# Gated cross-attention and FFN block on eight cores: attention queues reordered, two row sums moved to ScalarE

## The chip, the cores and the metric

One Trainium2 chip. The kernel runs on all 8 cores as one program, each core on one of the 8 sequences (128 tokens, 512 channels), without talking to the others. The metric is the device time in microseconds of the slowest core, in comparisons between runs of both kernels on the same chip.

## The reference

Each core computes, in fp32,

```
x   = x + tanh(g_xattn) * Attn(LN(x), ctx) @ Wo      # 32 query heads, 8 key/value heads, head size 16
x   = x + tanh(g_ffn)   * FFN(LN(x))
FFN(h) = LN( relu(h @ up)^2 @ down + ((h @ fc1) @ expert * r) @ fc2 ) * gamma + beta
r      = sum of the two largest of h @ gate          # per token
```

`Attn` is a softmax attention over the 128 context tokens with scale 1/4; four query heads share a key/value head.

## The kernel before

Every engine has its own queue, written out by hand, and the queues meet only in semaphores (`wait_ge` before an instruction, `then_inc` behind it). So the order of the work is the order of the calls in the blocks of each engine; nothing is scheduled.

The attention is worked in four blocks j = 0..3. A block holds two key/value heads (`par` = 0, 1) and their eight query heads. The steps of a block, with the function names that the queues call:

- TensorE projects the queries (`project_q`) and transposes them (`transpose_q`); ScalarE or VectorE copies the result to `qst` (`stack_queries`). The queries are split in a high and a low fp32r part (`query_high`, `query_low`).
- TensorE computes the scores once with the queries as rows (`scores(j, n)`, two halves, in `s_bank`); VectorE takes their maxima (`maxima`) and writes the negated maxima, split in two parts, into `q_split` (`negate_high`, `negate_low`). TensorE transposes these (`transpose_max`) into an `a_bank`, and they are copied below the stacked queries (`take_max`), so that the next product has the maximum already subtracted.
- TensorE computes the scores a second time, transposed (`scores_t(j, par)`, in `t_bank[par]`); ScalarE takes the exponential (`exponentials(j, par)`, `probs`). There are only two such banks, so `scores_t(j, par)` waits for the exponential of (j-1, par).
- TensorE multiplies with the values and a column of ones (`weigh_values(j)`, four column tiles of 32, in `o_bank[j % 2]`); the result is copied (`take_sums(j)`, to `sums`), transposed back (`transpose_sums`), divided by the sum (`head_outputs(j)` on VectorE: reciprocal and product, to `o_sb`), transposed (`transpose_out`) and copied (`take_out(j)`, to `oT`).
- `add_out(j, n)` on TensorE adds block j's share of the output product to half n of the channels, in `s_bank[n]`. Before that the rows of `wo_sb[:, j]` are centred: `sum_wo(j)` writes the negated row sum to `wo_mean[:, j, 0]`, `centre(j)` makes 512 * w + that sum.

Behind the last `add_out` come four small matmuls in column tiles with `wo_mean` (L880, called the mean matmuls here), then the FFN: projections `expand` and `project_first` (L899, L889) from `x2T`, which VectorE builds in `add_x`, later `contract_down` and `contract_fc2` (L917, L909). ScalarE and VectorE split the FFN weights in high and low parts meanwhile. The last steps are a layer norm on VectorE and the store.

Lines of the steps that the prediction speaks of: exponentials L304, `take_max` L300, `take_sums` L308 (ScalarE) and L497 (VectorE), `take_out` L312 and L505, `sum_wo` L510, `centre` L316 and L515, `head_outputs` L490 and L491, `transpose_max` L747, `scores_t` L755, `weigh_values` L768, `transpose_sums` L777, `transpose_out` L783, `add_out` L795.

Of the kernel before, what the change touches and what calls it, by code (L numbers as in the profile page):

```python
# [20 lines left out]
P = 128  # L21
D = 512
# [28 lines left out]
def flamingo_block(nc, x, keys, gates, wv, wq, wo, up, small, affine, down, out):  # L51
    stack = ExitStack()
    with stack:  # L53
        def sb(name, shape, dt=FP32):
            return stack.enter_context(nc.sbuf_tensor(name, shape, dt))
# [49 lines left out]
        sums = wq_sb[:, 0:2].rearrange("p j k c -> p (j k c)").rearrange("p (j q) -> p j q", j=BLOCKS)  # L105
        o_sb = sb("o_sb", [P, BLOCKS, 4, 2, HD])
        oT = sb("oT", [P, BLOCKS, P])
        wo_mean = sb("wo_mean", [P, KT, MEAN])


# [170 lines left out]
        def _(act):  # L281
# [58 lines left out]
            def square_high(u):  # L340
                act.wait_ge(relu_ready, u + 1)
                nc.scalar.activation(h_split(0, squares[u]), relu[:, squares[u], :], ACT.Square).then_inc(h_high, 1)

            def take_values():

                act.wait_ge(v_full, 1)
                act.wait_ge(tanh_ready, 1)
                nc.scalar.activation(v_ones[:, :, 0:HD], v_bank[:, 0:KVD].rearrange("p (h d) -> p h d", h=KV), ACT.Copy,
                                     scale=tgates[:, 0:1]).then_inc(v_ready, 1)

            query_high(0)
            act.wait_ge(sel_ready, 1)
            act.wait_ge(kT_full, 1)
            for par in range(PAR):
                nc.scalar.activation(kz[0:STACK, 0:2, par, :], tokens_of(s_bank[0], 2)[0:STACK], ACT.Copy,
                                     scale=own_rows[0:STACK, par:par + 1]).then_inc(kz_act, 1)
            query_high(2)
            stack_queries(1)
            act.wait_ge(gates_in, 16)
            nc.scalar.activation(tgates[:, :], gates_sb[:, :], ACT.Tanh).then_inc(tanh_ready, 1)  # L360
            query_high(3)
            stack_queries(2)
            take_max(0)
# [5 lines left out]
            exponentials(1, 0)  # L369
            exponentials(1, 1)  # L370
            take_max(2)
            take_sums(0)
            take_sums(1)
            exponentials(2, 0)
            take_max(3)
            exponentials(2, 1)
            take_out(0)
            exponentials(3, 0)
            exponentials(3, 1)
            centre(3)  # L380
            take_sums(3)
            take_out(2)
            take_out(3)
            for n in range(2):
# [37 lines left out]
        def _(dve):  # L422
# [80 lines left out]
            def take_out(j):  # L503
                dve.wait_ge(oT_full, j + 1)
                nc.vector.tensor_copy(oT[:, j, :], o_bank[j % 2][:, 0:P]).then_inc(oT_ready[j], 1)  # L505

            def sum_wo(j):

                dve.wait_ge(wo_in[j // per_wo], 16)
                nc.vector.tensor_reduce(out=wo_mean[:, j, 0:1], in_=wo_sb[:, j], axis=AX.X, op=ALU.add,  # L510
                                        negate=True).then_inc(wo_summed[j], 1)
# [33 lines left out]
            def square_low(u):  # L545
# [10 lines left out]
            dve.wait_ge(k_high, 1)  # L556
            nc.vector.tensor_tensor(k_split[:, :, 1, :], blocks_of(k_bank), k_split[:, :, 0, :].bitcast(FP32),
                                    ALU.subtract).then_inc(k_low, 1)
            stack_queries(0)
            dve.wait_ge(kT_full, 2)  # L560
            for par in range(PAR):
                nc.vector.tensor_scalar(kz[0:STACK, 2:4, par, :], tokens_of(s_bank[1], 2)[0:STACK],
                                        own_rows[0:STACK, par:par + 1], None, ALU.mult).then_inc(kz_dve, 1)

            query_high(1)
            query_low(1)
            maxima(0, 0)
# [8 lines left out]
            negate_low(1)  # L576
            maxima(2, 0)
            maxima(2, 1)
            dve.wait_ge(pool_const, 4)
            sum_wo(1)  # L580
            negate_high(2)
            negate_low(2)
            maxima(3, 0)
            maxima(3, 1)
            centre(1)
            negate_high(3)
            negate_low(3)
            sum_wo(0)
            head_outputs(0)
            head_outputs(1)  # L590
            sum_wo(3)
            take_out(1)
            centre(0)
            sum_wo(2)
            take_sums(2)
            centre(2)
            head_outputs(2)
            head_outputs(3)

            def add_x(n):  # L600
                ks = slice(2 * n, 2 * n + 2)
# [68 lines left out]
        def _(pe):  # L670
# [114 lines left out]

            def add_out(j, n):

                opens, closes = j == (0, 1)[n], j == BLOCKS - 1
                if opens:
                    pe.wait_ge(s_done, 2 * (BLOCKS - 1) + n + 1)  # L790
                pe.wait_ge(wo_centred[j], 1)
                pe.wait_ge(oT_ready[j], 1)
                for i in range(2):
                    k = 2 * n + i
                    last = nc.tensor.matmul(s_bank[n][:, i * P:(i + 1) * P], wo_sb[:, j, k * P:(k + 1) * P], oT[:, j, :],  # L795
                                            start=(opens and i == 0), stop=(closes and i == 1))
                if closes:
                    last.then_inc(attended, 1)
# [50 lines left out]
            transpose_max(2)  # L849
            weigh_values(0)  # L850
            weigh_values(1)
            scores_t(2, 0)
            transpose_sums(0)
            transpose_max(3)
            transpose_sums(1)
            scores_t(2, 1)
            transpose_out(0)
            scores_t(3, 0)
            transpose_out(1)
            scores_t(3, 1)  # L860
            weigh_values(2)
            add_out(1, 1)
            weigh_values(3)
            transpose_sums(2)
            add_out(0, 0)
            transpose_sums(3)
            add_out(0, 1)
            transpose_out(2)
            add_out(1, 0)
            transpose_out(3)  # L870
            add_out(2, 0)
            add_out(3, 0)
            add_out(2, 1)
            add_out(3, 1)

            for k in range(KT):
                rows = slice(k * MEAN, (k + 1) * MEAN)
# [119 lines left out]
```

## Time and profile before

| | us |
|---|---|
| median of 3 runs | 54.13 |
| lowest, highest | 53.90, 54.63 |
| the profiled execution's own time | 53.86 |
| its span, first to last instruction (core 5, the slowest) | 52.1 |
| spans of the 8 cores | 51.4 to 52.1 |

The profile is of one execution, on its slowest core; its times count from the start of the span. Engines: PE is TensorE's matmul, PEld its weight load, DVE VectorE, ACT ScalarE. Each line of the timeline has the start, the time that it took (of several in a row: from the first start to the last end), the engine, the source line and the operation; in brackets the idle time before it and who ended it. An fp32 matmul shows as two passes, so that a call of two matmuls has x4. The ends of matmuls are modelled, so their distances are best read from start to start. A digit of the slices is the busy share in tenths of one of 40 equal parts of the span.

### The profile page before, as it was taken

The page shows a single profiled execution, that of the slowest core. Times are in us where ns is not written, and L with a number is a line of the kernel's source. Part 1 is how long each engine was busy: PE and PEld are TensorE (multiplying, and loading weights), DVE is VectorE, ACT ScalarE, POOL GpSimd, SP SyncE. Part 2 cuts the span into 40 slices and gives each one's busy share as a digit, 9 for nine tenths or more (in the row PEclk, how much of TensorE's full clock was granted, in tenths as well). Part 3 has the DMA queues.
Part 4 walks back from the last instruction along what each step waited for, and adds up shares of the span by engine and source line. Part 5 has one row for each costly group of instructions (what it writes and reads, how often), then busy time and mean ns, then how long its engine had stood idle before and what let it go on. Part 6 is the DMA issues. An engine that isn't in the chain of part 4 may idle for free.

```text
span 52.1 us, 965 instructions; the slowest of 8 cores (51.4 to 52.1 us)
## 1 busy us (share of the span) xinstructions
PE 45.0 (86%) x338; PEld 37.2 (71%) x338; DVE 37.3 (72%) x95; ACT 28.1 (54%) x60; POOL 2.7 (5%) x12
## 2 busy tenths in 40 slices
PE   4998879999999999999999999999999999990000
PEld 3665657799999855625989799999999788750000
DVE  0899301999999997997527989849999995008910
ACT  4500230066789999995259996649997920000000
POOL 4800400000000000000000000000000000000400
PEclk9999999999999999999999999999999999999999
DMA  0698989997989999999999997400000000000031
GB/s 0 153 312 83 192 274 331 348 247 198 335 233 341 292 263 317 343 318 390 330 327 349 311 346 277 157 25 0 0 6 0 0 0 13 0 0 0 0 135 67
DMA packets 3317, 9.52 MB, mean 183 GB/s; under 512 B 496, under 2 KB 752, under 8 KB 3184
## 3 DMA queue, kind: packets, MB, share of 16 engines
q1 hardware_dynamic: 3312, 9.46, 61.1%
q8 instruction: 3, 0.05, 0.4%
q14 instruction: 2, 0.02, 0.1%
HBM read 9.19 MB, written 0.26 MB: 182 GB/s over the span
## 4 chain that ended last, share of the span: by engine, by line
issue 82%; DVE 8%; POOL 2%; POOLq 1%; DVEq 1%
DVE ident_r L432 2%; DVE kz L439 2%; DVE stats L446 1%; DVE xc L449 1%; POOLq L53 1%; POOL rstd L274 1%; DVE probs L665 1%; DVEq L53 1%; POOL ident L266 1%; POOL ident L264 0%; DVE mv L447 0%; DVE own_rows L436 0%; DVE vare L450 0%; POOLq L266 0%; POOLq L273 0%
## 5 line engine op out<-in xcount | busy, mean ns | idle before, releaser
L917 PE MATMUL s_bank<-down_split,qst 128*128 128x512 f32 x24 | 6.0, 398 | 0.0
L467 DVE TENSOR_REDUCE mx<-s_bank 128x4 f32<-128x512 f32 x8 | 5.2, 684 | 0.1
L537 DVE TENSOR_TENSOR down_split<-down_sb,down_split 128x512 fp32r<-128x512 f32 x8 | 5.2, 685 | 0.0
L917 PEld LDWEIGHTS s_bank<-down_split,qst 128*128 128x128 f32 x24 | 4.4, 188 | 1.0
L675 PE MATMUL t_bank<-const-bfloat16-1.0 128*128 128x256 bf16 x23 | 4.4, 369 | 0.8 <-PEq L993 0.8
L702 PE MATMUL o_bank<-wq_sb,xT 128*128 128x128 f32 x32 | 4.5, 285 | 0.3 <-ACT xT L284 0.3
L304 ACT ACTIVATE probs<-t_bank 128x512 f32<-128x512 f32 x8 | 4.7, 600 | 0.0
L795 PE MATMUL s_bank<-oT,wo_sb 128*128 128x128 f32 x32 | 4.6, 283 | 0.0
L334 ACT ACTIVATE down_split<-down_sb 128x512 fp32r<-128x512 f32 x8 | 4.6, 622 | 0.0
L795 PEld LDWEIGHTS s_bank<-oT,wo_sb 128*128 128x128 f32 x32 | 4.0, 191 | 0.6 <-issue 0.4
L675 PEld LDWEIGHTS t_bank<-const-bfloat16-1.0 128*128 128x128 bf16 x23 | 2.9, 131 | 1.8 <-issue 0.7
L702 PEld LDWEIGHTS o_bank<-wq_sb,xT 128*128 128x128 f32 x32 | 3.9, 191 | 0.5 <-ACT xT L284 0.5
L899 PE MATMUL t_bank<-x2T,up_sb 128*128 128x128 f32 x32 | 4.0, 278 | 0.0
L899 PEld LDWEIGHTS t_bank<-x2T,up_sb 128*128 128x128 f32 x32 | 3.7, 191 | 0.2 <-issue 0.2
L755 PE MATMUL t_bank<-qst,kz 128*128 128x512 f32 x8 | 3.7, 465 | 0.2
L733 PE MATMUL s_bank<-kz,qst 96*128 96x256 f32 x16 | 3.4, 307 | 0.0
L654 DVE BATCH_NORM_STATS2 stats<-s_bank 128x6 f32<-128x512 f32 x1 | 0.7, 699 | 3.1 <-PE s_bank L917 3.1
L277 POOL TENSOR_TENSOR rstd<-vare,mhalf 128x1 f32<-128x1 f32 x1 | 0.6, 552 | 42.3 <-DVE vare L656 42.3
L510 DVE TENSOR_REDUCE wo_mean<-wo_sb 128x1 f32<-128x512 f32 x4 | 2.7, 676 | 0.0
L290 ACT ACTIVATE q_split<-o_bank,rstd 128x256 fp32r<-128x256 f32 x3 | 1.4, 474 | 2.2 <-PE o_bank L702 2.2
L733 PEld LDWEIGHTS s_bank<-kz,qst 96*128 96x128 f32 x16 | 2.5, 190 | 0.1
L461 DVE SCALAR_TENSOR_TENSOR q_split<-o_bank,rstd,q_split 128x128 fp32r<-128x128 f32 x4 | 1.4, 346 | 1.6 <-ACT q_split L290 1.6
(117 smaller groups left out, 89.2 us busy)
## 6 DMA issues: line engine op xcount, KB each, us to landing
up_sb<-up SPq DMA_DIRECT2D x4, 512.0 KB, 16.7
down_sb<-down SPq DMA_DIRECT2D x4, 512.0 KB, 20.4
small_sb<-small SPq DMA_DIRECT2D x1, 1296.0 KB, 14.8
wq_sb<-wq SPq DMA_DIRECT2D x4, 256.0 KB, 6.4
wo_sb<-wo SPq DMA_DIRECT2D x2, 512.0 KB, 9.8
keys_sb<-keys SPq DMA_DIRECT2D x2, 256.0 KB, 6.0
affine_sb<-affine SPq DMA_DIRECT2D x1, 512.0 KB, 21.9
x_sb<-x SPq DMA_DIRECT2D x1, 256.0 KB, 2.6
```

What stands on the lines that cost most here:

```text
L304: nc.scalar.activation(probs[:, j, par, :], t_bank[par][:, :], ACT.Exp, scale=SCALE).then_inc(t_done, 1)
L334: nc.scalar.activation(down_split[:, 0, m], down_sb[:, m], ACT.Copy).then_inc(down_high[m], 1)
L467: nc.vector.reduce_max(mx[:, j, 4 * n:4 * n + 4], s_bank[n][:, :].rearrange("p (n k) -> p n k", n=4), AX.X).then_inc(s_done, 1)
L510: nc.vector.tensor_reduce(out=wo_mean[:, j, 0:1], in_=wo_sb[:, j], axis=AX.X, op=ALU.add, negate=True).then_inc(wo_summed[j], 1)
L537: nc.vector.tensor_tensor(down_split[:, 1, m], down_sb[:, m], down_split[:, 0, m].bitcast(FP32), ALU.subtract).then_inc(down_low[m], 1)
L675: nc.tensor.matmul(b[:, 0:2 * P], ones[:, 0:P], ones, start=True, stop=True)
L702: last = nc.tensor.matmul(q_bank(j), xT[:, k, :], wq_sb[:, j, k, :], start=(k == 0), stop=(k == KT - 1))
L733: last = nc.tensor.matmul(s_bank[n][:, g * PAR * P:(g + 1) * PAR * P], qst[0:STACK, j, 2 * n + g, :], kz[0:STACK, j].rearrange("p a t -> p ...
L755: nc.tensor.matmul(t_bank[par][:, :], kz[:, j, par, :], stacked(j), start=True, stop=True).then_inc(t_full, 1)
L795: last = nc.tensor.matmul(s_bank[n][:, i * P:(i + 1) * P], wo_sb[:, j, k * P:(k + 1) * P], oT[:, j, :], start=(opens and i == 0), stop=(cl ...
L899: last = nc.tensor.matmul(h_bank(u)[:, i * P:(i + 1) * P], up_sb[:, u, k, i * P:(i + 1) * P], x2T[:, k, :], start=(i + k == 0), stop=(i == ...
L917: last = nc.tensor.matmul(s_bank[0][:, :], h_split(part, slice(m, m + 1))[:, 0, :], down_split[:, w, m, :], start=(m + part + w == 0), sto ...
```

## The change

TensorE, ScalarE and VectorE get another order in the attention; no operation of TensorE is added or taken away. `take_sums(0)`, `take_out(0)`, `take_max(3)`, `take_sums(3)` and `centre(3)` go from ScalarE to VectorE. `take_sums(2)`, `centre(1)`, `centre(2)` and `stack_queries(0)` go from VectorE to ScalarE. The row sums `sum_wo(0)` and `sum_wo(3)` go to ScalarE, as a copy with scale -1 into a new tile `wo_copy` whose running sum over the row is written to `wo_mean`. The second half's `add_out` now ends with block 2 instead of block 3, and both halves open with block 0.

```diff
             def sum_wo(j):
+                act.wait_ge(wo_in[j // per_wo], 16)
+                nc.scalar.activation(wo_copy[:, :], wo_sb[:, j], ACT.Copy, scale=-1.0,
+                                     accum_out=wo_mean[:, j, 0:1]).then_inc(wo_summed[j], 1)
...
ScalarE
             query_high(0)
+            stack_queries(0)
             act.wait_ge(sel_ready, 1)
...
+            act.wait_ge(gates_in, 16)
+            nc.scalar.activation(tgates[:, :], gates_sb[:, :], ACT.Tanh).then_inc(tanh_ready, 1)
             query_high(2)
             stack_queries(1)
-            act.wait_ge(gates_in, 16)
-            nc.scalar.activation(tgates[:, :], gates_sb[:, :], ACT.Tanh).then_inc(tanh_ready, 1)
...
             take_max(2)
-            take_sums(0)
+            act.wait_ge(pool_const, 4)
+            sum_wo(0)
             take_sums(1)
             exponentials(2, 0)
-            take_max(3)
             exponentials(2, 1)
-            take_out(0)
             exponentials(3, 0)
             exponentials(3, 1)
-            centre(3)
-            take_sums(3)
+            take_sums(2)
+            centre(1)
+            centre(2)
+            sum_wo(3)
             take_out(2)
             take_out(3)
...
VectorE
-            stack_queries(0)
...
             maxima(2, 1)
-            dve.wait_ge(pool_const, 4)
-            sum_wo(1)
             negate_high(2)
             negate_low(2)
             maxima(3, 0)
             maxima(3, 1)
-            centre(1)
             negate_high(3)
             negate_low(3)
-            sum_wo(0)
+            take_sums(0)
+            dve.wait_ge(pool_const, 4)
+            sum_wo(1)
+            take_max(3)
             head_outputs(0)
             head_outputs(1)
-            sum_wo(3)
+            take_out(0)
             take_out(1)
             centre(0)
             sum_wo(2)
-            take_sums(2)
-            centre(2)
+            take_sums(3)
             head_outputs(2)
             head_outputs(3)
+            centre(3)
...
TensorE, add_out
-                opens, closes = j == (0, 1)[n], j == BLOCKS - 1
+                opens, closes = j == 0, j == (3, 2)[n]
```

TensorE's queue from the first `weigh_values` on, before. L768 is `weigh_values`, L755 `scores_t`, L777 `transpose_sums`, L747 `transpose_max`, L783 `transpose_out`, L795 `add_out`:

```order
L768 MATMUL o_bank1<-probs,v_ones 32x256 x4
L755 MATMUL t_bank0<-qst,kz 128x512
L777 MATMUL o_bank0<-ident,wq_sb 128x128 x2
L747 MATMUL a_bank1<-ident_r,q_split 128x128 x4
L777 MATMUL o_bank1<-ident,wq_sb 128x128 x2
L755 MATMUL t_bank1<-qst,kz 128x512
L783 MATMUL o_bank0<-ident,o_sb 128x128
L755 MATMUL t_bank0<-qst,kz 128x512
L783 MATMUL o_bank1<-ident,o_sb 128x128
L755 MATMUL t_bank1<-qst,kz 128x512
L768 MATMUL o_bank0<-probs,v_ones 32x256 x4
L795 MATMUL s_bank1<-oT,wo_sb 128x128 x2
```

The same stretch after the change, whose lines are numbered 10 higher (L778, L757, L765, L787, L793):

```order
L778 MATMUL o_bank1<-probs,v_ones 32x256 x4
L757 MATMUL a_bank1<-ident_r,q_split 128x128 x4
L765 MATMUL t_bank0<-qst,kz 128x512
L787 MATMUL o_bank0<-ident,wq_sb 128x128 x2
L765 MATMUL t_bank1<-qst,kz 128x512
L787 MATMUL o_bank1<-ident,wq_sb 128x128 x2
L765 MATMUL t_bank0<-qst,kz 128x512
L793 MATMUL o_bank0<-ident,o_sb 128x128
L765 MATMUL t_bank1<-qst,kz 128x512
L793 MATMUL o_bank1<-ident,o_sb 128x128
L778 MATMUL o_bank0<-probs,v_ones 32x256 x4
L778 MATMUL o_bank1<-probs,v_ones 32x256 x4
```

`transpose_max(3)` has moved ahead of `scores_t(2, 0)`, each `scores_t` now stands ahead of the transpose that it followed, and no `add_out` stands between the last two `weigh_values`.

ScalarE's queue from the copy of block 2's maxima (L300) on, before. L308 copies sums, L304 is an exponential, L312 copies `oT`, L316 centres:

```order
L300 ACTIVATE qst<-a_bank0 32x512
L308 ACTIVATE wq_sb<-o_bank0 128x256
L308 ACTIVATE wq_sb<-o_bank1 128x256
L304 ACTIVATE probs<-t_bank0 128x512
L300 ACTIVATE qst<-a_bank1 32x512
L304 ACTIVATE probs<-t_bank1 128x512
L312 ACTIVATE oT<-o_bank0 128x128
L304 ACTIVATE probs<-t_bank0 128x512
L304 ACTIVATE probs<-t_bank1 128x512
L316 ACTIVATE wo_sb<-wo_sb,wo_mean 128x512
L308 ACTIVATE wq_sb<-o_bank1 128x256
```

And after, where L301, L305, L309 and L317 are the same functions and L347 is the copy with a row sum:

```order
L347 ACTIVATE wo_copy,wo_mean<-wo_sb 128x512
L309 ACTIVATE wq_sb<-o_bank1 128x256
L305 ACTIVATE probs<-t_bank0 128x512
L305 ACTIVATE probs<-t_bank1 128x512
L305 ACTIVATE probs<-t_bank0 128x512
L305 ACTIVATE probs<-t_bank1 128x512
L309 ACTIVATE wq_sb<-o_bank0 128x256
L317 ACTIVATE wo_sb<-wo_sb,wo_mean 128x512 x2
L347 ACTIVATE wo_copy,wo_mean<-wo_sb 128x512
```

The four exponentials of blocks 2 and 3 have become neighbours; a copy with a row sum and one copy of sums stand ahead of them, two centrings and the other row sum behind.

VectorE's queue behind the last negated maxima, before (L510 is `sum_wo`, L515 `centre`, L505 `take_out`, L497 `take_sums`):

```order
L483 SCALAR_TENSOR_TENSOR q_split<-mx,q_split 128x4x2
L510 TENSOR_REDUCE wo_mean<-wo_sb 128x1
L490 RECIPROCAL rden<-o_bank0 128x8
L491 TENSOR_TENSOR o_sb<-o_bank0,rden 128x128
L490 RECIPROCAL rden<-o_bank1 128x8
L491 TENSOR_TENSOR o_sb<-o_bank1,rden 128x128
L510 TENSOR_REDUCE wo_mean<-wo_sb 128x1
L505 COPY oT<-o_bank1 128x128
L515 TENSOR_SCALAR wo_sb<-wo_sb,wo_mean 128x512
L510 TENSOR_REDUCE wo_mean<-wo_sb 128x1
L497 COPY wq_sb<-o_bank0 128x256
```

And after (L522, L527, L513, L505 in the same order, L517 `take_max`):

```order
L491 SCALAR_TENSOR_TENSOR q_split<-mx,q_split 128x4x2
L505 COPY wq_sb<-o_bank0 128x256
L522 TENSOR_REDUCE wo_mean<-wo_sb 128x1
L517 CAST qst<-a_bank1 32x512
L498 RECIPROCAL rden<-o_bank0 128x8
L499 TENSOR_TENSOR o_sb<-o_bank0,rden 128x128
L498 RECIPROCAL rden<-o_bank1 128x8
L499 TENSOR_TENSOR o_sb<-o_bank1,rden 128x128
L513 COPY oT<-o_bank0 128x128
L513 COPY oT<-o_bank1 128x128
L527 TENSOR_SCALAR wo_sb<-wo_sb,wo_mean 128x512
```

Three copies have come to VectorE around the outputs of blocks 0 and 1. The row sum of tile 1 stands there now; those of tiles 0 and 3 have gone to ScalarE.

## Rows read from the trace of the kernel before

**Rows 1.** Page, slices of TensorE and DMA; timeline of VectorE near the end.

```profile
PE   4998879999999999999999999999999999990000
...
DMA  0698989997989999999999997400000000000031
...
46.94 0.70 DVE L654 BATCH_NORM_STATS2 stats<-s_bank 128x6 f32<-128x512 f32 x1 [3.09 <-PE s_bank L917]
```

**Rows 2.** Timeline, TensorE, 19.9 to 28.9 us: start, time taken, line, operation.

```profile
19.93 0.50 PE L755 MATMUL t_bank<-qst,kz 128*128 128x512 f32 x1
...
20.49 0.54 PE L747 MATMUL a_bank<-ident_r,q_split 128*128 128x128 f32 x4
20.86 0.41 PE L777 MATMUL o_bank<-ident,wq_sb 128*128 128x128 f32 x2
...
22.45 0.47 PE L755 MATMUL t_bank<-qst,kz 128*128 128x512 f32 x1
...
23.42 0.71 PE L795 MATMUL s_bank<-oT,wo_sb 128*128 128x128 f32 x4
24.07 0.64 PE L768 MATMUL o_bank<-probs,v_ones 128*32 128x256 f32 x8
24.64 0.44 PE L777 MATMUL o_bank<-ident,wq_sb 128*128 128x128 f32 x2
...
26.02 0.27 PE L783 MATMUL o_bank<-ident,o_sb 128*128 128x128 f32 x1
26.13 0.61 PE L795 MATMUL s_bank<-oT,wo_sb 128*128 128x128 f32 x4
26.58 0.27 PE L783 MATMUL o_bank<-ident,o_sb 128*128 128x128 f32 x1
26.75 2.13 PE L795 MATMUL s_bank<-oT,wo_sb 128*128 128x128 f32 x16
28.82 0.42 PE L880 MATMUL a_bank<-oT,wo_mean 128*32 128x128 f32 x8
```

**Rows 3.** Timeline, ScalarE, 10 to 24 us.

```profile
10.38 0.83 ACT L355 ACTIVATE kz<-s_bank,own_rows 96x256 fp32r<-96x256 f32 x2 [2.78 <-PE s_bank L711]
...
18.11 1.10 ACT L304 ACTIVATE probs<-t_bank 128x512 f32<-128x512 f32 x2
19.24 0.59 ACT L300 ACTIVATE qst<-a_bank 32x512 fp32r<-32x512 f32 x1
19.86 0.66 ACT L308 ACTIVATE wq_sb<-o_bank 128x256 f32<-128x256 f32 x2
20.47 0.60 ACT L304 ACTIVATE probs<-t_bank 128x512 f32<-128x512 f32 x1
...
21.71 0.60 ACT L304 ACTIVATE probs<-t_bank 128x512 f32<-128x512 f32 x1
...
22.36 1.20 ACT L304 ACTIVATE probs<-t_bank 128x512 f32<-128x512 f32 x2
23.46 0.72 ACT L316 ACTIVATE wo_sb<-wo_sb,wo_mean 128x512 f32<-128x512 f32 x1
```

**Rows 4.** Timeline, VectorE, 9.8 to 24 us.

```profile
9.80 0.68 DVE L501 CAST qst<-a_bank 96x512 fp32r<-96x512 f32 x1
10.46 0.87 DVE L562 TENSOR_SCALAR kz<-s_bank,own_rows 96x256 fp32r<-96x256 f32 x2
...
17.11 0.67 DVE L510 TENSOR_REDUCE wo_mean<-wo_sb 128x1 f32<-128x512 f32 x1
...
17.98 1.28 DVE L467 TENSOR_REDUCE mx<-s_bank 128x4 f32<-128x512 f32 x2
...
20.77 0.21 DVE L490 RECIPROCAL rden<-o_bank 128x8 f32<-128x8 f32 x1 [0.24 <-PE o_bank L777]
...
21.55 0.29 DVE L491 TENSOR_TENSOR o_sb<-o_bank,rden 128x128 f32<-128x128 f32 x1
...
23.58 0.41 DVE L497 COPY wq_sb<-o_bank 128x256 f32<-128x256 f32 x1
```

More of the change, by code:

```diff
@@ L107, in flamingo_block @@
         oT = sb("oT", [P, BLOCKS, P])
+        wo_copy = sb("wo_copy", [P, D])
         wo_mean = sb("wo_mean", [P, KT, MEAN])
@@ L342, in square_high, with sum_wo @@
                 nc.scalar.activation(h_split(0, squares[u]), relu[:, squares[u], :], ACT.Square).then_inc(h_high, 1)
+            def sum_wo(j):
+                act.wait_ge(wo_in[j // per_wo], 16)
+                nc.scalar.activation(wo_copy[:, :], wo_sb[:, j], ACT.Copy, scale=-1.0,
+                                     accum_out=wo_mean[:, j, 0:1]).then_inc(wo_summed[j], 1)
             def take_values():
@@ L505, in take_out, with take_max @@
                 nc.vector.tensor_copy(oT[:, j, :], o_bank[j % 2][:, 0:P]).then_inc(oT_ready[j], 1)
+            def take_max(j):
+                dve.wait_ge(maxT_full, j + 1)
+                nc.vector.tensor_copy(stacked(j)[STACK:P], maxT_bank(j)[STACK:P, :]).then_inc(maxT_ready[j], 1)
             def sum_wo(j):
@@ L851, in _ @@
             weigh_values(1)
+            transpose_max(3)
             scores_t(2, 0)
             transpose_sums(0)
-            transpose_max(3)
+            scores_t(2, 1)
             transpose_sums(1)
-            scores_t(2, 1)
+            scores_t(3, 0)
             transpose_out(0)
-            scores_t(3, 0)
+            scores_t(3, 1)
             transpose_out(1)
-            scores_t(3, 1)
             weigh_values(2)
-            add_out(1, 1)
             weigh_values(3)
@@ L866, in _ @@
             transpose_sums(3)
+            add_out(1, 0)
+            transpose_out(2)
             add_out(0, 1)
-            transpose_out(2)
-            add_out(1, 0)
             transpose_out(3)
+            add_out(1, 1)
             add_out(2, 0)
             add_out(3, 0)
+            add_out(3, 1)
             add_out(2, 1)
-            add_out(3, 1)
             for k in range(KT):
```

## The prediction

> **What bounds the kernel now.** I read the slices of the page first, then the timeline of the attention stage, one engine at a time. TensorE's slices read 7 to 9 from the second to the 36th, the weights have stopped arriving long before that, and in the tail VectorE waits 3.09 us for TensorE's last matmul, until 46.94 [rows 1]. So the end follows TensorE. The question is how much TensorE loses between 19.93 us, where its order first changes, and 28.82 us, where the mean matmuls that close the attention start [rows 2]. Behind them stands work whose order stays.
>
> Next come TensorE's starts in this stretch. The distance from one start to the next is what a piece costs when nothing is waited for: 0.57 for `weigh_values` (24.07 to 24.64), 0.45 for an `add_out` (26.13 to 26.58), 0.37 for `transpose_max` (20.49 to 20.86), 0.11 for `transpose_out` (26.02 to 26.13) [rows 2]. Then ScalarE: from 18.11 to 22.36 + 1.20 = 23.56 it goes from piece to piece with little air, and six of the eight exponentials lie there [rows 3]. TensorE's `scores_t(3,1)` at 22.45 stands 0.14 behind the exponential that ends at 21.71 + 0.60 = 22.31: this bank is taken over with a hand-over of 0.14 [rows 2, 3]. From 19.9 to 24 us, then, ScalarE and TensorE hold each other up in turn; only after 24.64 is TensorE almost alone.
>
> **The change, part by part.** The front: `stack_queries(0)` goes from VectorE (0.68 us at 9.80) to ScalarE, which sits idle until 10.38. VectorE's `kz` products started at 10.46 together with the end of that copy, and ScalarE's, which had nothing in front of them, at 10.38, so at most 0.08 comes free on VectorE, and TensorE has projections of queries queued ahead of the scores that want it: 0 [rows 3, 4]. The tanh moves a little ahead inside idle time of ScalarE: 0. `sum_wo(1)` (0.67 at 17.11) leaves its place before the negated maxima of block 2. TensorE asks for these only after `scores_t(1,1)`, when they had long been ready: 0. For block 3 it counts. The maxima of block 3 ended at 17.98 + 1.28 = 19.26; without that sum the first of them no longer waits for VectorE but for its scores, some 0.3 earlier, and with `centre(1)` gone the negated pair is ready near 19.4 [rows 4]. `transpose_max(3)` can run straight behind the first two `weigh_values`, at 19.93.
>
> Here the sum starts. (a) `scores_t(2,0)` stood at 19.93 and now stands behind that transpose: 0.37 later by its price, and 0.03 more as my allowance for the first piece behind column-tiled matmuls. Its exponential moves by 0.40, from 20.47 to 20.87.
>
> (b) ScalarE must be free by then. After `take_max(2)`, which ends at 19.24 + 0.59 = 19.83, it runs `sum_wo(0)` and `take_sums(1)`. The trace has no copy with a running sum. The nearest rows are the exponentials (0.60) and the centring (0.72), both of 128x512, the second from SBUF to SBUF [rows 3]. I take 0.72, the row with the same source and target. Below, I see nothing under the 0.60 of one pass, and a gain is excluded, since the operation is new on ScalarE; above, I allow two full passes, 0.60 + 0.72 = 1.32. Neighbours on ScalarE overlap by 0.1 (two exponentials of 0.60 in 1.10 at 18.11), and two copies of sums took 0.66, so one is 0.38 and the next piece may begin 0.28 behind its start. With 0.72, `take_sums(1)` starts at 19.86 + 0.62 = 20.48 and the exponential could start at 20.76. It is in time by 0.11.
>
> (c) The chain of four exponentials. (2,0) runs 20.87 to 21.47; (2,1) starts 0.50 behind it and ends at 21.97. `scores_t(3,0)` takes over the bank at 21.47 + 0.14 = 21.61 and is done 0.50 later (its row: 0.50 at 19.93), so exponential (3,0) runs 22.14 to 22.74, and (3,1) 22.64 to 23.24. Before, the last one ended at 23.56, because `take_max(3)` (0.59) and `take_out(0)` stood among them; both are VectorE's now. So the chain starts 0.40 later and ends 0.32 earlier.
>
> (d) Does VectorE keep up with three more copies? `take_sums(0)`, 0.41 from about 19.5 on, behind the negated maxima (price from the row at 23.58), `sum_wo(1)` to 20.5, `take_max(3)` 0.68 (the row at 9.80) from 20.57 to 21.25, wanted at 21.6. The two `head_outputs` took from 20.77 to 21.55 + 0.29 = 21.84, that is 1.07, so they end at 22.32; `take_out(0)`, priced at the 0.29 of a 128x128 product, at 22.6 [rows 4]. TensorE's `transpose_out(1)` cannot stand before 22.4, and `weigh_values(2)` behind it, at about 22.66, wants `take_out(0)`. No term, but the cover is under 0.1 us; each tenth that VectorE slips here is hidden at first, because (e) waits for ScalarE anyway.
>
> (e) `weigh_values(3)` wants the last exponential: 23.24 + 0.14 = 23.38. Without that wait it would stand at 22.66 + 0.57 = 23.23. It stood at 24.07. `transpose_sums(2)` follows 0.57 behind, at 23.95, where it was 24.64: 0.69 earlier.
>
> (f) From there to the mean matmuls it was 28.82 - 24.64 = 4.18. One `add_out` more falls in it, since `add_out(1,1)` has left its place between the two `weigh_values`: + 0.45. A wait for the copies of `oT` goes (26.58 to 26.75 is 0.17 for a piece of 0.11): - 0.06. So 4.57, and the mean matmuls start at 28.52, 0.30 earlier. What could be late in (f): `centre(1)`, `centre(2)` and `sum_wo(3)` on ScalarE, three times 0.72 less the overlaps, from 23.7 to about 25.6, then `take_out(2)` to 25.9, asked for at 26.4; `centre(3)` on VectorE near 26.1, asked for at 26.9. All inside.
>
> Part of the gain is that the two `weigh_values` become neighbours. The `add_out` between them takes 24.07 - 23.42 = 0.65, where it takes 0.45 elsewhere [rows 2]. TensorEngine Tiling (Array Packing), section Key Properties, of the Trainium skill says that TensorE drains when the tiling mode changes. This trace agrees, with 0.20.
>
> The split of work between the engines, in rows: VectorE copies the sums in 0.41, ScalarE in 0.38; VectorE sums a tile of the weights in 0.67, ScalarE would pass over it in 0.72 [rows 3, 4]. ScalarE: Activation LUTs, section Step-by-step: what each stage is for, of the Trainium skill holds ScalarE to be closer to PSUM and VectorE to SBUF, and by this rule the swap is the wrong way round on both. In these rows that is 0.03 and 0.05 a piece, and the covers in (b) and (d) hold it.
>
> **The sum.** The profiled execution took 53.86, with a span of 52.1 and 1.76 around it. 0.30 less is 53.56. The median of the runs shown is 54.13, 0.27 above that execution, so beside the median I say 53.8. A bound from above: were the head (a) free and everything 0.40 earlier still, it would be 0.70, which is 53.4.
>
> **Rivals.** First, more is gained: the exponentials are no limit for `weigh_values(3)` (0.15 of wait, from (e)) and hand-overs are shorter than 0.14 in places; 0.5 gained, 53.6. For it: few pieces are left on ScalarE. Against: the hand-over of 0.14 is read from a row.
> Second, the 0.30 is gained at the mean matmuls and given back in the FFN, where ScalarE and VectorE split the weights; 54.1. For it: that work shares its engines with everything else. Against: at the end VectorE waits for TensorE, and TensorE's slices show no hole there [rows 1].
> Third, on the other side: the summing copy is dear. From 0.72 + 0.11 = 0.83 on, each further tenth shifts chain (c) and with it `weigh_values(3)` by a tenth, since all four exponentials queue behind it on ScalarE. At 1.13 the gain is gone. At 1.32 the chain is 0.49 late, which is 0.19 worse than before, and `sum_wo(3)`, started that much later and 0.6 longer, pushes `take_out(2)` from 25.9 to 27.0 where it is asked for at 26.9, 0.1 more: 54.4. For it: no row has such a copy. Against: the sum is taken in a pass that touches each element once anyway.
>
> **How the numbers follow.** Forecast 0.60, first rival 0.15, second 0.12, third 0.08; 0.05 for what I do not see. The cases span 53.4 to 54.4, and the runs shown scatter from 53.90 to 54.63, so I say 53.3 to 54.5. A measurement tells about 2% here, 1.08 us, and no case reaches that on either side: faster 0.03, same 0.93, slower 0.04.
>
> **What would show it.** Right: `scores_t(2,0)` near 20.35, the last exponential ending near 23.25, `weigh_values(3)` near 23.4, the mean matmuls near 28.5, the tail shifted by the same 0.3, and a summing copy of 0.6 to 0.8. Wrong: a summing copy above 0.83 with the first exponential waiting for it; a hole in TensorE after 24 us for a `centre` or a `take_out`; the mean matmuls earlier without an earlier last matmul.

## The result

| | before | changed |
|---|---|---|
| median, 6 runs each | 54.09 us | 53.55 us |
| ratio of the times | 1 | 0.9899, 95% interval 0.9864 to 0.9934 |
| profiled execution, its slowest core | 52.1 us (core 5) | 51.7 us (core 0) |

The change is 1.0% faster, 0.54 us by the medians, 0.4 to 0.7 by the interval. The interval lies wholly below 1, but the difference stays under the 2% that the prediction called a difference, so the outcome is "same", to which it had given 0.93. Its time was 53.8, which is 0.25 off.

Executions in which single cores ran longer are left out of the ratios in this document; the two medians above hold one each, and the profiled executions of two versions below (sums moved, own banks) are of this sort, but in the distances compared there all 8 cores agree.

The page of the changed kernel, its first line and TensorE's slices:

```profile
span 51.7 us, 968 instructions; the slowest of 8 cores (51.2 to 51.7 us)
...
PE   3997499799999999899999999999999999990000
```

Now the timeline, TensorE's rows from the first `weigh_values` on (core 0, where this point comes 0.14 us later than in the rows of before: the first `weigh_values` starts at 18.95 here and at 18.80 there):

```profile
18.95 1.19 PE L778 MATMUL o_bank<-probs,v_ones 128*32 128x256 f32 x16
20.07 0.53 PE L757 MATMUL a_bank<-ident_r,q_split 128*128 128x128 f32 x4
20.44 0.47 PE L765 MATMUL t_bank<-qst,kz 128*128 128x512 f32 x1
20.75 0.38 PE L787 MATMUL o_bank<-ident,wq_sb 128*128 128x128 f32 x2
20.89 0.48 PE L765 MATMUL t_bank<-qst,kz 128*128 128x512 f32 x1
21.20 0.41 PE L787 MATMUL o_bank<-ident,wq_sb 128*128 128x128 f32 x2
21.76 0.47 PE L765 MATMUL t_bank<-qst,kz 128*128 128x512 f32 x1
...
22.25 0.47 PE L765 MATMUL t_bank<-qst,kz 128*128 128x512 f32 x1
...
22.76 1.38 PE L778 MATMUL o_bank<-probs,v_ones 128*32 128x256 f32 x16
24.07 0.44 PE L787 MATMUL o_bank<-ident,wq_sb 128*128 128x128 f32 x2
24.34 0.61 PE L805 MATMUL s_bank<-oT,wo_sb 128*128 128x128 f32 x4
...
26.01 0.27 PE L793 MATMUL o_bank<-ident,o_sb 128*128 128x128 f32 x1
26.12 2.40 PE L805 MATMUL s_bank<-oT,wo_sb 128*128 128x128 f32 x20
28.45 0.43 PE L888 MATMUL a_bank<-oT,wo_mean 128*32 128x128 f32 x8
```

Against [rows 2]: `transpose_max` (L757) has gone ahead to 20.07, the four `scores_t` (L765) stand at 20.44, 20.89, 21.76 and 22.25, the last two `weigh_values` (L778) make one group from 22.76 on, and `transpose_sums(2)` (L787) starts at 24.07. Less the 0.14 that is 23.93, where it was 24.64. The mean matmuls (L888) start at 28.45, less 0.14 that is 28.31, where they were 28.82.

ScalarE's rows of the changed kernel, against [rows 3]:

```profile
19.38 0.59 ACT L301 ACTIVATE qst<-a_bank 32x512 fp32r<-32x512 f32 x1
19.99 0.63 ACT L347 ACTIVATE wo_copy<-wo_sb 128x512 f32<-128x512 f32 x1
20.53 0.18 ACT L347 ACTIVATION_READ_ACCUMULATOR wo_copy<-wo_sb 128x1 f32 x1
20.74 0.38 ACT L309 ACTIVATE wq_sb<-o_bank 128x256 f32<-128x256 f32 x1
21.02 1.08 ACT L305 ACTIVATE probs<-t_bank 128x512 f32<-128x512 f32 x2
22.27 1.09 ACT L305 ACTIVATE probs<-t_bank 128x512 f32<-128x512 f32 x2 [0.17 <-PE t_bank L765]
23.47 0.38 ACT L309 ACTIVATE wq_sb<-o_bank 128x256 f32<-128x256 f32 x1
```

The summing copy (L347) is two instructions: a pass of 0.63 and then a read of the accumulator of 0.18, and the next piece starts 0.75 behind the first one. The four exponentials (L305) stand in two pairs. `take_max(3)` is gone from between them. They end at 22.27 + 1.09 = 23.36.

VectorE's rows of the changed kernel, against [rows 4]; L517 is `take_max(3)`, L513 `take_out`:

```profile
20.70 0.70 DVE L517 CAST qst<-a_bank 32x512 fp32r<-32x512 f32 x1
21.43 0.21 DVE L498 RECIPROCAL rden<-o_bank 128x8 f32<-128x8 f32 x1
...
22.11 0.29 DVE L499 TENSOR_TENSOR o_sb<-o_bank,rden 128x128 f32<-128x128 f32 x1
22.39 0.29 DVE L513 COPY oT<-o_bank 128x128 f32<-128x128 f32 x1
22.87 0.29 DVE L513 COPY oT<-o_bank 128x128 f32<-128x128 f32 x1 [0.19 <-PE o_bank L793]
```

And the last stage, where VectorE waits for TensorE exactly as in [rows 1]:

```profile
46.57 0.70 DVE L664 BATCH_NORM_STATS2 stats<-s_bank 128x6 f32<-128x512 f32 x1 [3.09 <-PE s_bank L925]
```

To compare kernels, I use one distance from here on: from the first `weigh_values` to the mean matmuls, start to start, in every core, "the stretch". Before it is 9.99 to 10.02 us over the 8 cores, after the change 9.50 to 9.52. It repeats to 0.01 or 0.02, while whole runs scatter by half a microsecond, since the first `weigh_values` starts anywhere between 18.2 and 18.9 us in a core. What lies ahead of the first `weigh_values` (medians 18.57 and 18.58) and what lies between the mean matmuls and the last matmul (17.64 and 17.62) is the same in both kernels. So the stretch holds the whole gain: 0.51 us.

Its parts, as medians over the cores: the last exponential ends 0.34 earlier (4.41 us behind the first `weigh_values` instead of 4.76), and `weigh_values(3)` now starts 0.14 behind that end instead of 0.51, which is 0.36 more, since the `add_out` no longer stands in front of it. That is 0.70 at `weigh_values(3)`. From `transpose_sums(2)` on, 0.20 of it is given back: that `add_out` is worked there for 0.45, less 0.25 of pauses that it covers.

### The profile page after: what moved, and what is told of

Its sections match the earlier page's. It is cut to its first block, busy times and chain, and to the rows that moved or that the text cites. A ratio compares the mean times of both kernels' runs of the same rounds, so it can differ in the third digit from the quotient of the medians.

```text
span 51.7 us, 968 instructions; the slowest of 8 cores (51.2 to 51.7 us)
## 1 busy us (share of the span) xinstructions
PE 44.0 (85%) x338; PEld 37.1 (72%) x338; DVE 36.7 (71%) x94; ACT 29.5 (57%) x63; POOL 2.8 (5%) x12
## 2 busy tenths in 40 slices
DMA packets 3317, 9.52 MB, mean 184 GB/s; under 512 B 496, under 2 KB 752, under 8 KB 3184
## 4 chain that ended last, share of the span: by engine, by line
PE 59%; DMA 13%; ACT 10%; DVE 4%; issue 3%; SPq 3%; DVEq 1%
DMA wq_sb<-wq 13%; PE s_bank L925 11%; PE t_bank L907 7%; PE s_bank L805 7%; PE o_bank L712 6%; ACT probs L305 5%; PE s_bank L907 3%; PE o_bank L907 3%; PE o_bank L897 3%; PE s_bank L917 3%; PE o_bank L778 2%; PE s_bank L743 2%; PE a_bank L733 2%; PE a_bank L950 2%; SPq L241 2%
## 5 line engine op out<-in xcount | busy, mean ns | idle before, releaser
L305 ACT ACTIVATE probs<-t_bank 128x512 f32<-128x512 f32 x8 | 4.5, 598 | 0.2 <-PE t_bank L765 0.2
L805 PE MATMUL s_bank<-oT,wo_sb 128*128 128x128 f32 x32 | 4.1, 275 | 0.0
L765 PE MATMUL t_bank<-qst,kz 128*128 128x512 f32 x8 | 3.7, 460 | 0.1
L297 ACT ACTIVATE qst<-a_bank 96x512 fp32r<-96x512 f32 x4 | 2.4, 593 | 1.7 <-PE a_bank L733 1.6
```

The costliest lines, as they stand in the source:

```text
L297: nc.scalar.activation(stacked(j)[0:STACK], qT_bank(j)[0:STACK, :], ACT.Copy).then_inc(qst_ready[j], 1)
L305: nc.scalar.activation(probs[:, j, par, :], t_bank[par][:, :], ACT.Exp, scale=SCALE).then_inc(t_done, 1)
L765: nc.tensor.matmul(t_bank[par][:, :], kz[:, j, par, :], stacked(j), start=True, stop=True).then_inc(t_full, 1)
```

## The experiments

Medians over the 8 cores, in us. The starts count from the first `weigh_values`. `ts(2)` is `transpose_sums(2)`. The interval of a ratio is 0.003 to 0.006 to either side, which is 0.15 to 0.3 us; smaller differences between versions rest on the stretch alone, which comes from one profiled execution of each, in 8 cores.

| kernel | stretch | exp (2,0) | scores_t(3,0) | exp (3,1) | last weigh_values | ts(2) | ts(2) to mean | ratio to before, interval |
|---|---|---|---|---|---|---|---|---|
| before | 10.01 | 1.67 | 2.93 | 4.16 | 5.26 | 5.83 | 4.18 | |
| changed | 9.50 | 2.08 | 2.82 | 3.82 | 4.56 | 5.13 | 4.38 | 0.9899 (0.9864 to 0.9934) |
| front alone | 10.00 | 1.66 | 2.92 | 4.15 | 5.25 | 5.82 | 4.18 | 0.9986 (0.9955 to 1.0017) |
| `add_out` moved alone | 9.84 | 1.66 | 2.93 | 4.15 | 4.89 | 5.46 | 4.38 | 1.0006 (0.9958 to 1.0053) |
| no first sum | 9.43 | 2.00 | 2.74 | 3.74 | 4.48 | 5.05 | 4.38 | 0.9921 (0.9889 to 0.9954) |
| first sum twice | 10.11 | 2.69 | 3.43 | 4.43 | 5.17 | 5.74 | 4.38 | 1.0015 (0.9988 to 1.0041) |
| `take_max(3)` on ScalarE | 10.25 | 2.08 | 3.34 | 4.56 | 5.30 | 5.87 | 4.38 | 1.0065 (1.0033 to 1.0098) |
| `scores_t(2,0)` first | 9.57 | 2.08 | 2.81 | 3.88 | 4.62 | 5.19 | 4.38 | 0.9922 (0.9889 to 0.9955) |
| TensorE's queue alone | 10.70 | 2.06 | 3.32 | 4.62 | 5.37 | 6.32 | 4.38 | 1.0208 (1.0162 to 1.0254) |
| the other queues alone | 10.27 | 2.08 | 3.59 | 4.59 | 5.33 | 5.90 | 4.38 | 1.0120 (1.0052 to 1.0188) |
| sums moved | 9.43 | 2.00 | 2.74 | 3.74 | 4.48 | 5.05 | 4.38 | 0.9913 (0.9880 to 0.9947) |
| own banks | 9.30 | 2.08 | 2.51 | 3.53 | 4.29 | 4.93 | 4.38 | 0.9890 (0.9851 to 0.9929) |
| own banks, sums moved | 9.38 | 1.99 | 2.46 | 3.48 | 4.22 | 4.88 | 4.50 | 0.9860 (0.9801 to 0.9920) |
| changed, again | 9.50 | 2.08 | 2.81 | 3.82 | 4.56 | 5.13 | 4.38 | 0.9872 (0.9816 to 0.9928) |

**The front alone.**

```diff
 (ScalarE)  query_high(0)
+           stack_queries(0)
 (VectorE)
-           stack_queries(0)
```

The tanh stands ahead of `query_high(2)` as well.

> The kernel before, with the change's front alone (the copy of block 0's stacked queries on ScalarE, the tanh earlier). Theory: nothing waits for either, so the stretch from the first weigh_values to the mean matmuls stays at 10.01 us and the time within 0.1 us of before. Rival (the front brings part of the gain): the first scores start earlier against the core's own load of its weights, and 0.1 to 0.3 us go.

Stretch 10.00, the time the same within its interval. The theory holds. The rival says that the first scores start earlier; from TensorE's transposes of the keys (L711) to the first scores it is 1.65 us here and 1.64 before, and from those scores to the first `weigh_values` 7.22 in both. So the rival falls.

**One `add_out` moved alone**, in the kernel before.

```diff
             weigh_values(2)
-            add_out(1, 1)
             weigh_values(3)
...
             transpose_out(3)
+            add_out(1, 1)
             add_out(2, 0)
```

As `add_out(0, 1)` now comes before it, that one opens the second half's sum.

> The kernel before, with add_out(1,1) taken from between the last two weigh_values and put behind transpose_out(3); all else stays. Theory (the exponentials set weigh_values(3), and one add_out more behind transpose_out(3) covers the oT copies): weigh_values(3) at 23.56 + 0.14 = 23.70 on the clock of before's core 5, so 0.36 earlier; transpose_sums(2) to mean matmuls 4.38; the stretch from the first weigh_values to the mean matmuls 9.85 us, time -0.16 us. Rival A (the tile change and the add_out were all that held it): weigh_values(3) 0.57 behind weigh_values(2), stretch 9.57. Rival B (the pauses before the last add_outs stay, as the prediction had it, 4.57): stretch 10.04.

TensorE's rows of this kernel (core 3):

```profile
23.09 0.64 PE L768 MATMUL o_bank<-probs,v_ones 128*32 128x256 f32 x8
23.94 0.64 PE L768 MATMUL o_bank<-probs,v_ones 128*32 128x256 f32 x8 [0.21 <-ACT probs L304]
24.51 0.44 PE L777 MATMUL o_bank<-ident,wq_sb 128*128 128x128 f32 x2
...
26.45 0.27 PE L783 MATMUL o_bank<-ident,o_sb 128*128 128x128 f32 x1
26.56 2.40 PE L795 MATMUL s_bank<-oT,wo_sb 128*128 128x128 f32 x20
28.88 0.43 PE L880 MATMUL a_bank<-oT,wo_mean 128*32 128x128 f32 x8
```

`weigh_values(3)` starts 0.85 behind `weigh_values(2)`, not 0.57, and its wait is put down to an exponential. So the last exponential is next in line as soon as the `add_out` is gone: 5.26 goes to 4.89, 0.37 earlier, where 0.36 was expected, not the 0.69 of rival A. And the way from `transpose_sums(2)` to the mean matmuls is 4.38, not the 4.57 of rival B. The stretch is 9.84, a third of the gain of the whole change. The time does not confirm this (ratio 1.0006), nor does it contradict: 0.17 us is 0.003, inside the interval.

**The first sum left out, and doubled**, both in the changed kernel.

```diff
 (left out; centre(0) then does not wait for the sum)
-            sum_wo(0)
             take_sums(1)
...
             def centre(j):
-                dve.wait_ge(wo_summed[j], 1)
+                if j > 0:
+                    dve.wait_ge(wo_summed[j], 1)
 (doubled: a second pass, into tiles of its own)
+            act.wait_ge(wo_in[0], 16)
+            nc.scalar.activation(wo_copy2[:, :], wo_sb[:, 0], ACT.Copy, scale=-1.0,
+                                 accum_out=wo_extra[:, 0:1])
             sum_wo(0)
```

> The changed kernel without sum_wo(0): the row sums of tile 0 of the output weights are left out, and centre(0) uses the zero that the tile was filled with. Theory (the summing copy and the reading of its sum cost the first exponential 0.08 us, no more): exponential (2,0) starts 0.08 earlier, the stretch from the first weigh_values to the mean matmuls goes from 9.50 to 9.42 us. Rival (the whole 0.75 us that the sum holds ScalarE is on the path): 8.8 to 9.0.

> The changed kernel with a second summing copy of 0.75 us ahead of sum_wo(0) on ScalarE, into tiles that nobody reads. Theory (the four exponentials queue behind it and weigh_values(3) behind them; no slack is left, since the first exponential already starts 0.08 late): everything from the exponential of (2,0) on is 0.75 later, the stretch goes from 9.50 to 10.25 us and the time to 54.3. Rival (the exponentials are covered by VectorE's chain or by TensorE's own pace): under 0.3 us.

ScalarE's rows without the sum (core 3), where the exponential now waits for TensorE's scores:

```profile
20.32 0.39 ACT L309 ACTIVATE wq_sb<-o_bank 128x256 f32<-128x256 f32 x1 [0.28 <-PE o_bank L778]
21.00 1.09 ACT L305 ACTIVATE probs<-t_bank 128x512 f32<-128x512 f32 x2 [0.30 <-PE t_bank L765]
```

And with two sums (core 2):

```profile
20.05 0.64 ACT L383 ACTIVATE wo_copy<-wo_sb 128x512 f32<-128x512 f32 x1
20.59 0.19 ACT L383 ACTIVATION_READ_ACCUMULATOR wo_copy<-wo_sb 128x1 f32 x1
20.68 0.61 ACT L349 ACTIVATE wo_copy<-wo_sb 128x512 f32<-128x512 f32 x1
...
21.69 1.08 ACT L307 ACTIVATE probs<-t_bank 128x512 f32<-128x512 f32 x2
```

Without it the exponential starts 0.08 earlier and the stretch is 0.07 shorter. With a second one the first exponential is 0.61 later, and so is everything behind it and the stretch. The second copy costs 0.63 from start to start (20.05 to 20.68) and not the 0.75 I had assumed, since the pass overlaps the read of the accumulator ahead of it (20.59 to 20.78); that is the difference to the 10.25 expected. The theory holds: behind the first exponential there is no cover at all, and the sum costs 0.08 in the change as made. In this run the way from the mean matmuls to the last matmul is 17.50, 0.12 shorter than in the changed kernel, all of it in `contract_down`; why stays open.

**`take_max(3)` back on ScalarE**, in the changed kernel, between the exponentials of (2,0) and (2,1).

> The changed kernel with take_max(3) back on ScalarE, between the exponentials of (2,0) and (2,1). Theory: exponential (2,1) starts 0.75 later, (3,1) ends 0.74 later, so the stretch is 10.24 us, 0.2 above before, and the time 54.3. Rival (VectorE's chain matters as much, and 0.68 us come free there): the stretch stays under 9.8 us.

ScalarE's rows (core 3):

```profile
21.00 0.59 ACT L305 ACTIVATE probs<-t_bank 128x512 f32<-128x512 f32 x1
21.61 0.59 ACT L301 ACTIVATE qst<-a_bank 32x512 fp32r<-32x512 f32 x1
22.23 1.84 ACT L305 ACTIVATE probs<-t_bank 128x512 f32<-128x512 f32 x3
```

10.25 against 10.24 expected. The exponential (2,1) moves from 2.56 to 3.31 behind the first `weigh_values`, and all the rest with it. The two exponentials around the copy start 1.23 apart (21.00 to 22.23), where neighbours in the changed kernel start 0.48 apart. Taking this one copy of 0.59 us out of the chain is worth 0.75 in the changed kernel, more than the whole change brings.

**`scores_t(2,0)` ahead of `transpose_max(3)`**, in the changed kernel.

> The changed kernel with scores_t(2,0) ahead of transpose_max(3) again; all else stays. Theory (ScalarE could not start the exponential before 2.08 us behind the first weigh_values anyway, and VectorE's head_outputs queue behind take_max(3), which gets its input 0.3 later): scores_t(3,1) and weigh_values(2) 0.2 to 0.3 later, stretch 9.7. Rival (the 0.40 that the prediction charged for the transpose at the head is a real cost of the chain): exponentials 0.4 earlier, stretch 9.1 to 9.2.

9.57. The scores go back to 1.12 and the exponential does not follow: 2.08, as before. Rival out. The theory had the direction and too large a size (9.7): `scores_t(3, 1)` is 0.06 late, not 0.2 or more. So the place of `transpose_max(3)` ahead of this one `scores_t` is worth 0.06 by itself.

**TensorE's queue alone, and the other queues alone.** First the kernel before with the changed queue of TensorE; then the changed kernel with TensorE's old order from the second `weigh_values` to the third:

```diff
             weigh_values(1)
-            transpose_max(3)
             scores_t(2, 0)
             transpose_sums(0)
-            scores_t(2, 1)
+            transpose_max(3)
             transpose_sums(1)
-            scores_t(3, 0)
+            scores_t(2, 1)
             transpose_out(0)
-            scores_t(3, 1)
+            scores_t(3, 0)
             transpose_out(1)
+            scores_t(3, 1)
             weigh_values(2)
```

> The kernel before with TensorE's changed queue (transpose_max(3) ahead, add_out in its new places), ScalarE and VectorE as before. Theory (the gain comes from taking take_max(3) and take_out(0) out of the chain of exponentials; TensorE's order alone only starts that chain later): exponential (2,0) 2.10 behind the first weigh_values, (3,1) starts at 4.65, weigh_values(3) at 5.39, stretch 10.34, 0.33 above before and 0.5 above the run with the add_out moved alone. Rival (TensorE's order is what gains): 9.5 to 9.8.

> The changed kernel (its ScalarE and VectorE queues, its add_out places) with TensorE's order of before from the second weigh_values to the third. The mirror image of the run with TensorE's queue alone. Theory (copies and order need each other: with transpose_max(3) late, VectorE's take_max(3) and the head_outputs behind it are late, and transpose_out(0) holds up scores_t(3,0)): scores_t(3,0) 3.66 behind the first weigh_values, weigh_values(3) at 5.4, stretch 10.37, 0.36 above before. Rival (the copies alone bring the gain): 9.5 to 9.8.

Two rows of TensorE from the first (core 2), `scores_t(3, 0)` and `transpose_sums(2)`:

```profile
22.60 0.50 PE L755 MATMUL t_bank<-qst,kz 128*128 128x512 f32 x1 [0.63 <-ACT qst L300]
...
25.60 0.44 PE L777 MATMUL o_bank<-ident,wq_sb 128*128 128x128 f32 x2 [0.32 <-DVE wq_sb L497]
```

And from the second (core 6), VectorE's `take_max(3)` and TensorE's `transpose_out(0)`:

```profile
20.96 0.70 DVE L517 CAST qst<-a_bank 32x512 fp32r<-32x512 f32 x1 [0.46 <-PE a_bank L757]
```

```profile
22.28 0.33 PE L793 MATMUL o_bank<-ident,o_sb 128*128 128x128 f32 x1 [0.59 <-DVE o_sb L499]
```

Either half alone is slower than before: by 0.69 and by 0.26 us in the stretch, by 2% and 1% in time. In the first, `scores_t(3, 0)` waits 0.63 for `take_max(3)` on ScalarE, as the theory says, and `weigh_values(3)` comes at 5.37 for the 5.39 expected. What I had not seen is the last 0.38, from 5.37 + 0.57 to 6.32: `take_sums(2)` still stands behind the row sums on VectorE and `transpose_sums(2)` waits for it. In the second, `take_max(3)` waits for its late transpose, `head_outputs` queue behind it, and TensorE, in order, waits 0.59 at `transpose_out(0)` with `scores_t(3, 0)` behind it. These are the steps expected, with each number 0.07 to 0.1 smaller. The two versions are not exact halves: both keep the changed places of `add_out`, which alone bring 0.17, so against that version they lose 0.86 and 0.43. The copies and TensorE's order need each other. Which of the moves inside TensorE's order counts most was not run one by one, beyond the 0.06 above.

**The sums moved**, an attempt at the 0.08 of the first exponential: in the changed kernel `take_sums(1)` goes to VectorE, `sum_wo(1)` behind `take_out(1)`, `sum_wo(2)` to ScalarE and `sum_wo(3)` to VectorE.

> The changed kernel with take_sums(1) on VectorE, so that only sum_wo(0) stands before the exponentials; sum_wo(1) moves behind take_out(1) on VectorE, sum_wo(2) goes to ScalarE and sum_wo(3) to VectorE. Theory (0.08 of lateness of the first exponential goes, nothing else becomes late): stretch 9.42. Rival (a sum or a centring is late for its add_out): a pause in front of an add_out, 9.6 to 9.9.

The stretch is 9.43, for 9.42 expected: the same number as without the sum, with all of the work done.

**Own banks for block 3's transposed scores**, in the changed kernel.

```diff
+        def score_bank(j, par):
+            return (s_bank if j == 3 else t_bank)[par]
...
             def scores_t(j, par):
-                if j > 0:
+                if j == 3:
+                    pe.wait_ge(s_done, 2 * BLOCKS)
+                elif j > 0:
                     pe.wait_ge(t_done, PAR * (j - 1) + par + 1)
...
             scores_t(3, 0)
-            transpose_out(0)
             scores_t(3, 1)
+            transpose_out(0)
             transpose_out(1)
```

> The changed kernel with block 3's transposed scores in the two banks that the row-wise scores have left, so that scores_t(3,0) and (3,1) no longer wait for the exponentials of block 2 to free theirs, and stand next to each other. Theory (what is left is the take-over of these banks: 0.25 us before scores_t(3,0) and 0.17 before weigh_values(3)): the four exponentials run end to end, scores_t(3,0) at 2.51 behind the first weigh_values, the last exponential ends at 4.15, then VectorE's outputs set weigh_values(2) at 3.80 and weigh_values(3) follows at 4.37; stretch 9.31, 0.2 below the changed kernel. Rival (VectorE already sets the pace): 9.50 as it is.

Rows of core 5, TensorE and ScalarE; L783 are the first `weigh_values`, L770 the scores in their new banks, L308 the exponentials, L893 the mean matmuls:

```profile
18.12 1.20 PE L783 MATMUL o_bank<-probs,v_ones 128*32 128x256 f32 x16
...
20.20 1.08 ACT L308 ACTIVATE probs<-t_bank 128x512 f32<-128x512 f32 x2
...
20.63 0.73 PE L770 MATMUL s_bank<-qst,kz 128*128 128x512 f32 x2
...
21.16 1.10 ACT L308 ACTIVATE probs<-s_bank 128x512 f32<-128x512 f32 x2
...
27.43 0.42 PE L893 MATMUL a_bank<-oT,wo_mean 128*32 128x128 f32 x8
```

The exponentials run end to end, 20.20 to 22.26, and the stretch is 27.43 - 18.12 = 9.31 in this core, 9.30 in the median, for 9.31 expected. Two steps on the way differ and cancel: `weigh_values(3)` starts at 4.29 and not 4.37, still 0.14 behind the last exponential, so the exponentials set it and not VectorE's outputs; and `transpose_sums(2)` stands 0.64 behind it instead of 0.57, as it now waits for the copy of the sums, 0.05 behind that copy's end. This version changes the banks and the place of `scores_t(3, 1)` at once; the share of each was not measured. Together with the sums moved:

> The kernel with own banks for block 3's transposed scores, and also the sums moved as in the run of that name. Theory (with own banks the exponentials no longer set the pace, VectorE's take_max(3) and head_outputs do, and these do not move): the 0.08 that moving the sums brought before is gone, stretch 9.30 as with the banks alone; time beside before 0.986. Rival (both add up): 9.22.

It is 9.38, worse than the banks alone by this measure; its time, 0.9860, cannot be told from the others. Both the expectation and its rival miss. The head does gain 0.05 at `transpose_sums(2)`, since the exponentials do still set the pace, but `sum_wo(1)` ahead of `centre(0)` on VectorE is now late. The rows of VectorE (core 0), the sum and `centre(0)`, which ends at 24.25:

```profile
23.18 0.68 DVE L524 TENSOR_REDUCE wo_mean<-wo_sb 128x1 f32<-128x512 f32 x1
23.77 0.48 DVE L529 TENSOR_SCALAR wo_sb<-wo_sb,wo_mean 128x512 f32<-128x512 f32 x1
```

and of TensorE, `transpose_sums(2)` and the `add_out` that waits for it, 0.33 behind where it is 0.27 in the rows of the changed kernel above, 24.07 to 24.34. Another 0.07 is lost behind its first pass, inside the row of 0.68 that otherwise reads 0.61. The two together are the 0.12 between 4.50 and 4.38.

```profile
24.03 0.44 PE L792 MATMUL o_bank<-ident,wq_sb 128*128 128x128 f32 x2
24.36 0.68 PE L810 MATMUL s_bank<-oT,wo_sb 128*128 128x128 f32 x4
```

The changed kernel was run again beside it:

> The changed kernel again, on the same chip as the version with the own banks. All theories: stretch 9.50 and time 0.99 of before; it is the yardstick for that version, which should be 0.2 us faster, 0.004 of the time, about what the interval can just tell.

Its stretch repeats, 9.50, and its ratio is 0.9872. The version with the own banks is 0.20 us shorter in the stretch of every core. In time it cannot be told from the changed kernel: 0.9890 against 0.9899 and 0.9872, each with 0.3 to 0.6 per cent on either side.

## Why the prediction was right, and where it was not

The forecast was 0.30 less, the measured 0.54 (0.51 in the stretch) lies in the stated range and goes the way that was forecast. Point by point, with 0.14 taken off for the later start in core 0:

- The front: 0, and 0 when run alone.
- (a) Head: `scores_t(2, 0)` 0.40 later forecast, 0.37 measured (1.125 to 1.496 behind the first `weigh_values`). But to call it the cause of the later exponential was only half right. With the scores back at their old place the exponential stays at 2.08, since ScalarE holds it.
- (b) The summing copy: forecast 0.72 for its row and 0.11 in time; it is 0.63 and a read of 0.18 behind it, 0.75 from start to start where I had 0.62, and so 0.08 too late. A miss of 0.19 us in this term, which cost 0.07 in the end, as leaving the sum out shows. The prediction had named a copy above 0.83 with the exponential waiting as a sign of being wrong. With its read the copy took 0.81, and the exponential did wait: the cover that it saw was not there.
- (c) The chain: forecast to end at 23.24, measured 23.22. Its two errors, an input that came 0.06 earlier and a ScalarE that was later, nearly cancel, so that the closeness of this number is partly luck. Doubling the sum (+0.61 for +0.61) and putting `take_max(3)` back (+0.75) show that it is the chain which sets the pace.
- (d) VectorE in time: `take_max(3)` ends at 21.40 (21.26 on the clock of before, 21.25 forecast), `take_out(0)` at 22.68 (22.54, 22.6 forecast). No term, and none appeared.
- (e) `transpose_sums(2)`: 23.95 forecast, 23.93 measured, by the same luck. The 0.57 taken for a `weigh_values` holds in front of a transpose; two neighbours stood 0.50 apart with the own banks (3.78 to 4.29). Nothing hung on it, since the exponential came last.
- (f) This is the step that failed, in its size. I took 4.18 + 0.45 - 0.06 = 4.57; it is 4.38. In the rows of before I had seen only one wait, the 0.06 ahead of 26.75. The rest was inside a merged row: from 26.75 to 28.82 [rows 2] four `add_out` take 2.07; in the changed kernel five take 28.45 - 26.12 = 2.33, so that four are 1.88. 0.19 of pauses sat in that row: pass by pass, the starts stand 0.11 apart, but three of them come late: the second pass of `add_out(2, 0)` by 0.07, and the first two of `add_out(3, 0)` by 0.04 and 0.07. These two `add_out` need the last copies of `oT`. An `add_out` that needs neither of these covers them now. The changed kernel also swaps `add_out(0, 1)` and `add_out(1, 0)` and the last two `add_out`; moving only `add_out(1, 1)` in the kernel before, with the others where they were, gives the same 4.38. The missing 0.2 of the forecast is this term.
- The 0.20 that the prediction puts down to the drain at the change of tiling was in the sums of (e) and (f). No run tests the drain by itself. The two last `weigh_values` stood 1.21 apart before and 0.50 apart with the own banks, so the `add_out` between them cost at least 0.71, which is 0.26 more than its 0.45 (the 0.50 is itself set by the last exponential). In the run with the `add_out` moved alone they stood 0.85 apart, as the wait for the exponential took half of the place.
- The FFN passes the gain on whole: 17.64 and 17.62 from the mean matmuls to the last matmul, which settles the second rival.
- The first rival had the size, 0.5, but not by its mechanism: the hand-overs are as long as I had read them (`scores_t(3, 0)` starts 0.74 behind the exponential of (2,0) in both runs with the sum changed, 2.00 to 2.74 and 2.69 to 3.43, which is the 0.60 of the exponential and 0.14). The exponentials still hold `weigh_values(3)`: it starts 0.14 behind the end of the last one. The 0.2 that the rival had and the forecast lacked comes from (f).
- The third rival, the dear copy, is right about the slope (0.61 for 0.61) and wrong about the price: 0.81 in all, not 1.32.

## What to carry to other kernels

A copy that stands between two links of a chain can cost its whole length and more at the end (0.75 us for 0.59 here); what moving it to a neighbour brings hangs on when its own input comes there. Half of such a move can be worse than none, as the two versions with one half show. A merged row of a timeline can hide waits: divide its length by the number of its pieces and compare with the pace of the same piece elsewhere. And when two engines pass few buffers back and forth, a bank that has fallen free elsewhere can take a wait out of the chain: here it took 0.20 us off the stretch, beyond what the change had brought.

## What the runs showed of the hardware

An activation with a running sum is followed by an instruction of its own that reads the accumulator, 0.18 to 0.19 us on ScalarE's queue. From the start of the summing copy to the start of the next piece it was 0.75 us, where the row itself reads 0.63. The Trainium skill, page ScalarE: Activation LUTs, section What ACT_TABLE_LOAD costs, gives 186 ns and 0.833 ns an element for an activation with immediate scale and bias, an estimate of 0.61 for 512 elements; the pass agrees, and the read comes on top. A second summing copy directly behind it came in after 0.63, so its pass runs over part of the read.

The hand-over from an exponential on ScalarE to the matmul that takes its bank was 0.14 us in every kernel where nothing else held that matmul, and so was the one from the last exponential to `weigh_values(3)`, in every kernel in which no `add_out` stood between.
